# Another static order for the items of a fused attention kernel on all four engines

**Profile.** The page is one execution under the profiler, slowest core; times in us unless marked ns, Lnnn a source line. Parts: engine busy times, 40 slices in busy tenths (PEclk is TensorE's granted clock), DMA queues, the critical chain, the costliest instruction groups (busy, mean ns, idle before and its releaser), DMA issues.

```text
span 182.4 us, 3092 instructions; the slowest of 8 cores (176.2 to 182.4 us)
## 1 busy us (share of the span) xinstructions
PE 153.8 (84%) x924; PEld 107.4 (59%) x924; DVE 126.2 (69%) x318; ACT 108.5 (59%) x252; POOL 88.7 (49%) x149
## 2 busy tenths in 40 slices
PE   0279286805999999989999999999999999999980
PEld 0278154603888987736757564656475757578850
DVE  1372489998899974569297979796395857430883
ACT  3445295820166836979699999797888967221000
POOL 7345179993089958663064387353222332102311
PEclk9999957985899999997899999999999999999997
DMA  1874971330000002410613423762105000000033
GB/s 1 247 222 129 352 176 60 93 137 0 4 0 0 0 6 80 159 29 5 215 44 100 159 59 88 183 198 75 68 4 144 0 0 5 2 0 2 3 121 106
DMA packets 11458, 14.93 MB, mean 82 GB/s; under 512 B 4273, under 2 KB 5106, under 8 KB 11442
## 3 DMA queue, kind: packets, MB, share of 16 engines
q1 hardware_dynamic: 11442, 14.74, 26.9%
HBM read 12.73 MB, written 1.09 MB: 76 GB/s over the span
## 4 chain that ended last, share of the span: by engine, by line
PE 71%; DVE 12%; DMA 7%; SPq 3%; ACT 2%; issue 2%; POOLq 0%; DVEq 0%; POOL 0%
PE ps_o L756 11%; PE ps_pt L731 11%; PE ps_g L675 10%; DMA ks_row<-L_cond_k_scale 7%; PE ps_g L771 6%; PE ps_s L771 6%; PE ps_s L721 5%; DVE nv_blk L1241 4%; PE ps_s L722 4%; PE ps_pt L741 2%; DVE wq_lo L455 2%; PE ps_o L675 2%; PE ps_s L675 2%; PE ps_g L645 1%; PE ps_s L645 1%
## 5 line engine op out<-in xcount | busy, mean ns | idle before, releaser
L1445 DVE CUSTOM_DVE_ANT_0 pr<-ps_s,tb,nsn 128x512 f32<-128x512 f32 (+1 forms) x64 | 33.7, 544 | 16.1 <-PE ps_s L722 15.3
L977 ACT ACTIVATE pr<-pr,mn 128x512 f32<-128x512 f32 (+1 forms) x64 | 35.4, 553 | 4.5 <-DVE mn L1445 3.9
L731 PE MATMUL ps_pt<-ident,pr 128*128 128x128 f32 x160 | 24.9, 280 | 0.3
L731 PEld LDWEIGHTS ps_pt<-ident,pr 128*128 128x128 f32 x160 | 18.6, 142 | 8.0 <-issue 3.4
L756 PE MATMUL ps_o<-pts,v 128*64 128x512 f32 (+3 forms) x128 | 22.5, 451 | 0.0
L721 PE MATMUL ps_s<-ka,qa 128*128 128x512 f16 (+1 forms) x64 | 19.5, 305 | 0.9 <-DVE mn L1445 0.8
L722 PE MATMUL ps_s<-kb,qb 65*128 65x512 f16 (+1 forms) x64 | 19.2, 302 | 0.0
L1460 DVE COPY pts<-ps_pt 128x512 f32<-128x512 f32 x23 | 15.7, 686 | 3.2 <-PE ps_pt L731 2.8
L1105 POOL TENSOR_TENSOR rq<-qssg,half 128x8 f32<-128x8 f32 x8 | 14.1, 1763 | 2.7 <-DVE qssg L1379 2.7
L615 PE MATMUL ps_s<-wo_hi,ot_lo 128*128 128x512 f32 x8 | 4.2, 625 | 13.0 <-DVE ot_lo L1303 13.0
L721 PEld LDWEIGHTS ps_s<-ka,qa 128*128 128x128 f16 x64 | 6.2, 98 | 12.1 <-issue 6.6
(11 more groups left out here) (261 smaller groups left out, 406.4 us busy)
## 6 DMA issues: line engine op xcount, KB each, us to landing
tb<-bias_rows SPq DMA_DIRECT2D x8, 512.0 KB, 4.4
xs<-x SPq DMA_DIRECT2D x8, 256.0 KB, 5.9
qa<-L_cond_Wq SPq DMA_DIRECT2D x4, 512.0 KB, 14.5
xs<-L_cond_Wout SPq DMA_DIRECT2D x4, 512.0 KB, 4.6
pr<-L_cond_w SPq DMA_DIRECT2D x2, 512.0 KB, 8.0
qb<-qa SPq DMA_DIRECT2D x7, 128.0 KB, 2.3
out<-xs SPq DMA_DIRECT2D x3, 256.0 KB, 2.0
tb<-L_cond_b SPq DMA_DIRECT2D x1, 256.0 KB, 10.7
```

The source lines that it names most:

```text
L731: mm = pe.transpose(ps_pt[n % 2][:, col + (t - b) * P:col + (t - b + 1) * P], pr[:, slot(p, h), S_AT[t] + (t - b) * P:S_AT[t] + (t - b + 1 ...
L977: act.activation(e, e, ACT.Exp, bias=mn[:, s, t:t + 1], scale=-1.0, accum_out=rs[:, s, t:t + 1]).then_inc(exp_done, 1)
L1445: dve.tensor_tensor_reduce(pr[:, s, S_AT[t]:S_AT[t] + S_N[t]], ps_s[i % SBANKS][:, 0:S_N[t]], tb[p % 2][:, h, 0:S_N[t]], 1.0, nsn[:, t, 2 ...
```

**Starting point.**

- time, median of 2 runs: 185.58 us (185.21 to 185.95)
- the profiled execution, its own time: 184.01 us
- its span, slowest core (core 6): 182.4 us
- spans of the 8 cores: 176.2 to 182.4 us
- granted TensorE clock of the cores: 0.943 to 0.967
- busy: PE, DVE, ACT, POOL: 153.8, 126.2, 108.5, 88.7 us

**Reference program.**

```python
xn = ln(x, g_norm)
q = (xn @ Wq).reshape(b, n, HEADS, DIM_HEAD).transpose(0, 2, 1, 3)   # Wq 512 x 1024
kv = xn @ Wkv                                                        # Wkv 512 x 128
k, v = (kv[..., :DIM_HEAD], kv[..., DIM_HEAD:])
k = jnp.concatenate([nk, k], axis=1)                                 # the null key and value
v = jnp.concatenate([nv, v], axis=1)
q = l2norm(q) * q_scale
k = l2norm(k) * k_scale
sim = jnp.einsum('bhid,bjd->bhij', q, k) * SCALE
h = silu(ln(pos @ w0 + b0, g0)); h = silu(ln(h @ w1 + b1, g1)); h = h @ w2 + b2
sim = sim + bias                                                     # h[i - j], a table per head
attn = softmax(where(causal or masked, -max, sim))
out = einsum('bhij,bjd->bhid', attn, v) -> (512, 1024)
return x + ln(out @ Wout, g_out)
```

**Change tried.** Only `SCHEDULE` is changed: the same items, on nearly always the same engine, in another order. No function is changed. All of it moves somewhere; of the lead, the stretch from the first hidden layer to the first projection, and of the pairs, where the parts of Wout (`hi_wo`, `lo_wo`) have gone. A line of only "..." leaves entries out.

```diff
...
-    turn_roots:0 warm_up:1 mean_x:1 mean_x:2 scale_net:0 lo_w1:0@gpsimd hi_w1:1 mean_x:3 scale_net:1 hi_hidden:0 null_key:0
-    scale_net:2 root_x:0 silu_net:0 hidden_product:0 lo_w1:1@vector hi_hidden:1 hi_wq:0 root_null_key:0 shift_x:0 lo_hidden:0
-    hidden_product:1 scale_null_key:0 normalise_x:0 lo_wq:0@vector null_key_weights:0 hi_wq:1 scale_net:3 hi_hidden:2 hidden_low:0
-    hidden_low:1 lo_wq:1@vector normalise_x:1 hidden_low:2 hidden_product:2 null_key_weights:1 silu_net:1 null_weights:0
-    normalise_x:2 hi_wq:2 hidden_low:3 lo_hidden:1 normalise_x:3 hidden_low:4 lo_wq:2@gpsimd null_weights:1 hidden_low:5 hi_wq:3
-    turn_x:0 hidden_low:6 turn_x:1 null_value_columns:0 hi_x:0 place_mask:0 hidden_low:7 turn_x:2 hi_hidden:3 lo_x:0
-    null_key_weights:2 turn_x:3 hi_x:1 hidden_product:3 silu_net:2 lo_x:1 hi_x:2 lo_hidden:2 silu_net:3 lo_wq:3@gpsimd lo_x:2
-    hidden_low:8 hi_x:3 hidden_low:9 lo_hidden:3 hidden_low:10 hidden_low:11 lo_x:3 hidden_low:12 hidden_low:13 hi_wo:0 sum:0
-    null_key_weights:3 hidden_low:14 project_q:0 null_weights:2 sum:1 stats:0 lo_wo:0@gpsimd hidden_low:15 sum:2 square_q:0
-    project_q:1 hi_wo:1 mean:0 sum_q:0 centre:0 root_hidden:0 stats:1 lo_wo:1@gpsimd silu:0 null_weights:3 project_q:2 square_q:1
...
+    warm_up:1 scale_net:1 hi_hidden:0 mean_x:0 hi_hidden:1 stats_x:3 silu_net:0 mean_x:1 mean_x:2 mean_x:3 silu_net:1 scale_net:2
+    root_x:0 hi_w1:0 lo_hidden:0 hi_hidden:2 shift_x:0 hidden_product:0 lo_w1:0@gpsimd scale_net:3 normalise_x:0 normalise_x:1
+    silu_net:2 normalise_x:2 null_key:0 lo_hidden:1 hi_w1:1 root_null_key:0 hidden_product:1 scale_null_key:0 lo_hidden:2
+    normalise_x:3 lo_w1:1@vector hi_wq:0 null_key_weights:0 hidden_low:0 turn_x:0 hi_x:0 lo_wq:0@vector turn_x:1 turn_x:2 turn_x:3
+    hi_x:1 lo_x:0 hidden_low:1 hidden_low:2 hi_x:2 hidden_product:2 null_key_weights:1 null_weights:0 hi_wq:1 lo_x:1 hi_x:3
+    hidden_low:3 hidden_low:4 hi_wq:2 hidden_low:5 lo_x:2 hidden_low:6 hidden_low:7 hidden_product:3 hi_hidden:3 lo_wq:2@gpsimd
+    lo_x:3 silu_net:3 null_weights:1 hi_wq:3 lo_hidden:3 hidden_low:8 hidden_low:9 lo_wq:1@vector hidden_low:10 lo_wq:3@gpsimd
+    hidden_low:11 hidden_low:12 hidden_low:13 hidden_low:14 sum:0 project_q:0 sum:1 stats:0 null_key_weights:2 sum:2 mean:0 stats:1
+    hidden_low:15 square_q:0 project_q:1 stats:2 mean:1 sum_q:0 null_key_weights:3 null_weights:2 project_q:2 square_q:1 sum:3
+    square_q:2 sum_q:1 root_hidden:0 null_weights:3 root_q:0 project_q:3 mean:2 stats:3 hi_wkv:0 centre:0 silu:0 root_hidden:1
...
+    drain_q:1 lo_q:3@vector scale_q:4 square_q:5 turn_q:2 turn_k:0 drain_q:2 sum_q:5 flip_v:0 turn_q:3 place_mask:0 drain_v:0
+    root_q:5 project_q:6 hi_q:4 null_value_columns:0 drain_q:3 lo_q:4@vector null_scores:2 drain_k:0 first_pair:0 null_scores:3
+    null_scores:4 scale_q:5 hi_wo:1 scores:0 lo_q:5@gpsimd scores:1 add_bias:0 scores:2 hi_q:5 square_q:6 add_bias:1 scores:3
...
+    lo_q:6@vector denominator:1 lo_wo:0@gpsimd exponent:9 add_bias:10 scores:11 scores:12 add_bias:11 exponent:10 turn:2 invert:0
...
+    exponent:14 drain:4@vector scores:17 drain_q:4 null_distance:2 null_distance:3 add_bias:16 lo_wo:1@gpsimd turn:6 drain:5
...
+    exponent:15 denominator:2 null_exponent:3 turn_q:6 denominator:3 hi_wo:2 add_bias:18 lo_q:7@gpsimd add_bias:19 scores:21
...
+    drain:8@vector scores:23 add_bias:22 exponent:18 turn:10 drain_q:6 scale_out:0 scores:24 turn_q:7 drain:9@vector pv:3 hi_wo:3
...
```

More of the change, by code:

```diff
@@ L58 @@
 SCHEDULE = [(e.split(":")[0], int(e.split(":")[1].split("@")[0]), e.partition("@")[2]) for e in """
-    small_constants:0 fill:0 sums_net:0 mean_net:0 centre_net:0 line_net:0 moments_by_part:0 stats_x:0 moments_net:0 split_net:0
-    line_net:1 stats_x:1 rest_net:0 warm_up:0 line_net:2 guard_net:0 line_net:3 stats_x:2 root_net:0 mean_x:0 stats_x:3 hi_w1:0
-    turn_roots:0 warm_up:1 mean_x:1 mean_x:2 scale_net:0 lo_w1:0@gpsimd hi_w1:1 mean_x:3 scale_net:1 hi_hidden:0 null_key:0
-    scale_net:2 root_x:0 silu_net:0 hidden_product:0 lo_w1:1@vector hi_hidden:1 hi_wq:0 root_null_key:0 shift_x:0 lo_hidden:0
@@ L71 @@
[L71 to L110, removed]
@@ L111 @@
-    drain:33@scalar add_bias:51 null_distance:12 exponent:49 scores:52 drain:34@scalar pv:16 add_bias:52 exponent:50
-    null_exponent:12 exponent:51 scores:53 turn:35 exponent:52 denominator:12 add_bias:53 scores:54 invert:12 pv:17 add_bias:54
-    drain:35 spread:12 turn:36 exponent:53 scale_out:5 scores:55 turn:37 add_bias:55 exponent:54 scores:56 drain:36@vector
-    null_distance:13 drain:37@scalar out:2 add_bias:56 hi_out:5 scores:57 null_exponent:13 out:3 lo_out:5@gpsimd exponent:55
-    add_bias:57 exponent:56 scores:58 turn:38 add_bias:58 denominator:13 out:4 exponent:57 drain:38@vector turn:39 invert:13
@@ L116 @@
-    exponent:58 spread:13 pv:18 drain:39@scalar scores:59 turn:40 add_bias:59 scores:60 null_distance:14 exponent:59
-    drain:40@vector null_exponent:14 pv:19 denominator:14 add_bias:60 invert:14 scores:61 exponent:60 spread:14 pv:20 add_bias:61
-    scores:62 turn:41 exponent:61 add_bias:62 scores:63 turn:42 drain:41 add_bias:63 out:5 null_distance:15 drain:42@vector
-    exponent:62 null_exponent:15 turn:43 scale_out:6 exponent:63 out:16 drain:43@scalar denominator:15 invert:15 hi_out:6 turn:44
@@ L120 @@
-    spread:15 out:11 drain:44@vector turn:45 lo_out:6@vector pv:21 drain:45@scalar turn:46 pv:22 drain:46@vector turn_null:0 pv:23
-    hi_null:0 out:6 lo_null:0 out:12 turn:47 out:17 drain:47 out:24 scale_out:7 out:13 hi_out:7 out:18 lo_out:7@gpsimd out:14
-    out:19 out:7 out:20 out:25 out_null:0 out:15 stats_out:0 out:21 mean_out:0 root_out:0 centre_out:0 out_null:1 out:22
-    stats_out:1 out:26 add_residual:0 out:23 mean_out:1 root_out:1 centre_out:1 out:27 out_null:2 add_residual:1 out:28
@@ L124 @@
-    stats_out:2 out:29 mean_out:2 out:30 centre_out:2 root_out:2 out:31 add_residual:2 out_null:3 stats_out:3 mean_out:3
-    root_out:3 centre_out:3 add_residual:3
+    warm_up:0 small_constants:0 line_net:0 fill:0 sums_net:0 mean_net:0 centre_net:0 moments_by_part:0 moments_net:0 split_net:0
+    line_net:1 guard_net:0 line_net:2 rest_net:0 stats_x:0 line_net:3 root_net:0 stats_x:1 stats_x:2 turn_roots:0 scale_net:0
+    warm_up:1 scale_net:1 hi_hidden:0 mean_x:0 hi_hidden:1 stats_x:3 silu_net:0 mean_x:1 mean_x:2 mean_x:3 silu_net:1 scale_net:2
@@ new lines @@
+    square_q:2 sum_q:1 root_hidden:0 null_weights:3 root_q:0 project_q:3 mean:2 stats:3 hi_wkv:0 centre:0 silu:0 root_hidden:1
+    lo_wkv:0 root_hidden:2 scale_q:0 square_q:3 turn_hidden:0 keys_values:0 mean:3 silu:1 centre:1 root_hidden:3 centre:2 root_q:1
+    centre:3 silu:2 sum_q:2 silu:3 turn_hidden:1 turn_hidden:2 scale_q:1 drain_hidden:0 root_q:2 turn_hidden:3 hi_q:0 keys_values:1
+    sum_q:3 drain_hidden:1 lo_q:0@vector hi_q:1 root_q:3 drain_hidden:2 lo_q:1@vector drain_hidden:3 scale_q:2 hi_wo:0
@@ new lines @@
+    table_product:0 scale_q:3 turn_q:0 square_k:0 square_k:1 project_q:4 take_kv:0 hi_q:2 drain_q:0 root_k:0 finish_table:0
+    square_q:4 null_scores:0 scale_k:0 null_scores:1 turn_q:1 lo_q:2@gpsimd project_q:5 copy_k:0 sum_q:4 hi_q:3 lo_k:0 root_q:4
+    drain_q:1 lo_q:3@vector scale_q:4 square_q:5 turn_q:2 turn_k:0 drain_q:2 sum_q:5 flip_v:0 turn_q:3 place_mask:0 drain_v:0
+    root_q:5 project_q:6 hi_q:4 null_value_columns:0 drain_q:3 lo_q:4@vector null_scores:2 drain_k:0 first_pair:0 null_scores:3
@@ new lines @@
+    null_scores:4 scale_q:5 hi_wo:1 scores:0 lo_q:5@gpsimd scores:1 add_bias:0 scores:2 hi_q:5 square_q:6 add_bias:1 scores:3
+    add_bias:2 scores:4 null_values:0 add_bias:3 null_scores:5 sum_q:6 exponent:0 scores:5 exponent:1 add_bias:4 scores:6 root_q:6
+    exponent:2 add_bias:5 scores:7 exponent:3 exponent:4 turn:0 add_bias:6 turn:1 null_scores:6 first_null_values:0 add_bias:7
+    scores:8 null_distance:0 scale_q:6 drain:1@scalar null_distance:1 scores:9 denominator:0 scores:10 exponent:5 turn_q:4
@@ new lines @@
+    add_bias:8 exponent:6 project_q:7 hi_q:6 drain:0@vector null_exponent:0 add_bias:9 null_exponent:1 exponent:7 exponent:8
+    lo_q:6@vector denominator:1 lo_wo:0@gpsimd exponent:9 add_bias:10 scores:11 scores:12 add_bias:11 exponent:10 turn:2 invert:0
+    add_bias:12 square_q:7 turn:3 scores:13 drain:2@scalar invert:1 scores:14 sum_q:7 pv:0 exponent:11 spread:0 exponent:12
+    drain:3@vector spread:1 add_bias:13 pv:1 root_q:7 scores:15 turn:4 add_bias:14 exponent:13 turn:5 add_bias:15 scores:16
@@ new lines @@
+    exponent:14 drain:4@vector scores:17 drain_q:4 null_distance:2 null_distance:3 add_bias:16 lo_wo:1@gpsimd turn:6 drain:5
+    turn_q:5 scale_q:7 scores:18 drain:6@scalar turn:7 scores:19 hi_q:7 add_bias:17 null_exponent:2 drain:7@vector scores:20
+    exponent:15 denominator:2 null_exponent:3 turn_q:6 denominator:3 hi_wo:2 add_bias:18 lo_q:7@gpsimd add_bias:19 scores:21
```

(36 more changed lines are left out.)

**Estimate beforehand.** The prediction took TensorE to bound the kernel from the first Q projection on, with GpSimd the next limit ahead of it. 10 us gained less 2.5 us given back made 7.5 us, hence 178.0 us, range 173.5 to 182.5.

**Effect.** Faster: a run takes 4.8% less time than it did.

The kernel after takes 0.952 of the time before (95% interval 0.946 to 0.958): 176.2 us against 185.1 us, 8.9 us less. The median of all its executions is 189.62 us, because in some of them a group of cores ran at a lower clock; those are left out of every comparison here, before and after alike.

The account below looks back on a forecast made before the run.

Parts of the forecast that it names:

- only an earlier start of the projections could pay: From the first Q projection, at 46.44 us, TensorE binds, so the change pays only by starting the projections earlier.
- the copies were held up by GpSimd: Ahead of the first Q projection, VectorE's four tiny null value column copies, 8.19 us, seem held up by GpSimd's long operations.
- The step that GpSimd is the next limit: Ahead of the first projection, GpSimd completes Wq at 35.1 to 36.5 us; projection starts about 36.5 us, 10 us earlier.
- The step that 2.5 us are given back: Behind the projections' start, VectorE keeping up costs 1 to 2 us; ScalarE's last Wout part awaiting its transfer, about 1 us.
- The fear that waits repeat in the pairs: Late exponents leave TensorE short of turns by 1.5 us or more in each of eight pairs, 12 us, ending at 187.5 us.

**Why the prediction was right, and where it was not.**

The main cause of the measured 8.9 us: ahead of the first Q projection VectorE spent its time in tiny operations that could not go on beside GpSimd's products of 128x1024, with the low parts of x and of the hidden layer behind them in its list. The four copies of null value columns took 8.19 us there and 0.79 us in their new place. Two changes to the kernel before, each by itself, show this for the copies. Moving only them gave 4.1 us (0.978 of the time, 0.971 to 0.984). Leaving them where they were but writing them by a reduction, with the same data on the same engine, gave 5.0 us (0.973, 0.967 to 0.978). Averaged over the eight cores instead of taken from the slowest, the span went from 180.4 to 175.0 and 174.3 us, where the whole change brings it to 172.3.

Putting only the copies back ahead of the low parts of x in the kernel after took the whole gain (1.000, 0.996 to 1.004). This agrees, but proves less: in that order 3.9 to 7.6 us of the loss were a wait for the copies' transfer, and 4.6 to 6.2 us the copies themselves. Moving the mask beside the copies gave 6.4 us (0.965, 0.958 to 0.973), but the average over the cores was 174.6 us, as with the copies alone, so a share of the mask is not shown. What the remaining 3.9 to 4.8 us are made of is not shown either: the earlier x and the removal of two of GpSimd's operations from the lead were not told apart, and the new lead by itself, before the old pairs, kept only 2.6 us of all.

Point by point:

- That only an earlier start of the projections could pay was right in the main. In the profiled executions the median core starts them 9.8 us earlier and ends 10.2 us earlier; the slowest core, which is the metric, gains 6.7 us at the start and 7.6 at the end. Its reason, that TensorE alone sets the time from there on, was too strong. With two reductions of VectorE moved behind the start, the projections began 2.1 us earlier and the K/V products no earlier (49.3 and 49.1 us). And of the slowest core's gain 1.5 us lie behind its first score tile: its scores took 73.0 us before, 1.5 more than those of each other core, and 70.9 after.
- That the copies were held up by GpSimd was right, and named as a guess then. Each ended 0.03 to 0.04 us after an operation of GpSimd. Written by a reduction in the same place all four took 0.77 us. The Trainium skill, on its page "SBUF — State Buffer", section "Who interferes with whom", says that copies and tensor-scalar operations can take a pair of ports that VectorE shares with GpSimd, that the engine that comes second then waits for the whole instruction, and that reductions never contend on this chip. The traces agree for GpSimd's products of 128x1024: beside one of them a copy took 2.3 us, a tensor-scalar operation 1.3 to 2.4 us and a reduction 0.17 us. They differ for its root over 128x8 elements, beside which the four copies took 0.79 us together.
- The step that GpSimd is the next limit, with VectorE's list "about as long" and the first projection at about 36.5 us, 10 us earlier, failed. GpSimd's parts of Wq were whole at 35.35 us, as forecast, but VectorE's list was longer. On the slowest core a low part of the hidden layer ended on it only at 38.20 us, the first projection began at 39.70, and its second chunk waited until 41.51 us for VectorE's last part of Wq. So 6.7 us came of that term and not 10, and counted at the end of the first projection 5.6. Beside GpSimd VectorE's parts of Wq took 3.38 to 3.44 us in the kernel after, and 1.22 us where GpSimd was idle. The same section of the Trainium skill says that an instruction of VectorE with two inputs in SBUF contends with one of GpSimd that reads SBUF, and these numbers agree. With two reductions taken out of VectorE's list, and none of GpSimd's changed, the projections began 2.1 us earlier.
- The step that 2.5 us are given back, by VectorE behind the projections and by ScalarE waiting for the last part of Wout, failed too. From first projection to first score the median core takes 34.3 us, as before (34.4); the last high part of Wout kept ScalarE waiting for its transfer on one core alone, for 0.76 us; and the scores take 70.9 us, 0.5 less. Two terms were missed in opposite directions, 3.3 us too much gained and 2.5 us too much given back. That 178.0 us lies near the 176.2 us measured is luck to that extent.
- The clock was no term of the sum, and it should have been. The kernel before was granted 0.67 from 40 to 50 us, behind 7.49 us of idle TensorE; after, 0.93. On the slowest core after, the first three of the first projection's 12 matmuls still ran at the lower level (0.63 us long and 0.43 apart, later 0.40 and 0.23), where before all but the first ran at the higher one. That is an estimated 0.6 us of what it had won. The two levels are 1.2 and 2.4 GHz.
- The fear that waits repeat in the pairs did not come true for this order, but it was no idle one. The new lead with the old pairs, two of GpSimd's parts of Wout laid into the first two pairs, kept 2.6 us (0.986, 0.980 to 0.992), its scores taking 75.5 us. With those two parts in the lead instead, behind the start of the projections, nothing was kept (0.999, 0.994 to 1.004), and from first projection to first score it took 43.3 us. The new pairs behind the old lead gave nothing either (1.000, 0.997 to 1.004). The gain needs the early lead and a harmless place for GpSimd's long operations.

**What to carry to other kernels.**

A tiny operation with a duration of microseconds is a wait: put its end beside the ends of the other engines' operations before calling it work. Copies and tensor-scalar operations in SBUF cost VectorE up to one whole operation of GpSimd each, here 2.1 to 2.4 us, so keep them away from GpSimd's long stretches, write them as a reduction, or let VectorE work from PSUM there. Look at every core: one item moved was worth 4.1 us on the slowest core and 5.4 us in the mean. When a stretch is shortened, list what its neighbours do at the durations that they have under contention, and give the long operations that are pushed out a place just as carefully as those that are pulled in.

**What the runs showed of the hardware that was not expected.**

- Not every operation of GpSimd holds VectorE. In the kernel after, four copies took 0.79 us together and the mask 0.42 us while GpSimd's root over 128x8 elements lasted from 69.83 to 71.69 us; beside products of 128x1024 the same copies took 2.3 us each.
- Operations of VectorE that read PSUM were not lengthened: the low parts of x took 0.66 to 0.75 us in all traces, beside a busy and an idle GpSimd.
- Freeing a place moves the wait to the next item that can be held: with the copies moved away or written by a reduction the mask took 1.34 and 2.41 us in place of 0.41 on the slowest core, and with the mask moved too low parts of the hidden layer took 2.37 and 1.98 us in place of 0.69.
